# Selecting products two trips back, and the self term through the accumulator

## The diff under test

In the windows stage, TensorE does `edges(g-2)` in trip g in place of `edges(g-1)`, and the parts of the values have two buffers. The self term is no longer added by VectorE: a product of the 32-bit identity with the 128x512 self term opens the PSUM bank ahead of the messages, and ScalarE copies the finished bank out. The load of the self term is issued behind the eight message loads, and now waits for `picked` in place of `y`. Stores move one trip back.

```diff
-        v_part = parts_of(part_of(arena, SL, GT, KEY))
+        v_part = [parts_of(part_of(arena, SL, GT, KEY)) for _ in range(2)]
...
                     if g >= RING:
-                        sp.wait_ge(w["y"], g - RING + 1)
-                    sp.dma_start(x_in[b][:, :, :], self_of(g)).then_inc(x_loaded[b], 16)
-                    if g >= RING:
                         sp.wait_ge(w["picked"], g - RING + 1)
                     for k in range(GT):
                         sp.dma_start(chunk[b][0:CH, k, :], message[bass.ds(sp.snap(at[k]), CH), :]).then_inc(ch_loaded[b], 16)
+                    sp.dma_start(x_in[b][:, :, :], self_of(g)).then_inc(x_loaded[b], 16)
...
-                def finish(g):
-                    b = g % RING
-                    dve.wait_ge(w["o_ps"], g + 1)
-                    dve.wait_ge(x_loaded[b], x_before[b] + nth(g) * 16)
-                    if g >= RING:
-                        dve.wait_ge(stored[b], x_before[b] + (nth(g) - 1) * 16)
-                    nc.vector.tensor_tensor(y[b][:, :, :], x_in[b][:, :, :],
-                                            ps[o_bank[g % 2]][:, :].rearrange("p (k c) -> p k c", c=D),
-                                            ALU.add).then_inc(w["y"], 1)
...
                 def value_left(g):
                     dve.wait_ge(w["high"], g + 1)
+                    if g >= 1:
+                        dve.wait_ge(w["v"], g)
...
                         scans(g + 1)
-                    if g >= 1:
-                        finish(g - 1)
...
                     if g >= 2:
                         pe.wait_ge(w["y"], g - 1)
+                    pe.wait_ge(x_loaded[b], x_before[b] + nth(g) * 16)
+                    nc.tensor.matmul(ps[o_bank[c]][:, :], ident[:, :], x_in[b][:, :, :].rearrange("p k c -> p (k c)"),
+                                     start=True, stop=False)
                     for k in range(GT):
                         for n in range(PARTS):
                             last = nc.tensor.matmul(ps[o_bank[c]][:, D * k:D * k + D], pick[c][0:KC, k, :], chunk_p[b][0:KC, k, n, :],
-                                                    start=(k == 0 and n == 0), stop=False)
+                                                    start=False, stop=False)
...
                         permute(g + 1)
-                    if g >= 1:
-                        edges(g - 1)
+                    if g >= 2:
+                        edges(g - 2)
                     outer(g)
                     neighbours(g)
+                edges(WG - 2)
                 edges(WG - 1)
...
+                def finish(g):
+                    b = g % RING
+                    act.wait_ge(w["o_ps"], g + 1)
+                    if g >= RING:
+                        act.wait_ge(stored[b], x_before[b] + (nth(g) - 1) * 16)
+                    nc.scalar.activation(y[b][:, :, :], ps[o_bank[g % 2]][:, :].rearrange("p (k c) -> p k c", c=D),
+                                         ACT.Copy).then_inc(w["y"], 1)
...
                     act.wait_ge(w["v_ps"], g + 1)
-                    if g >= 1:
-                        act.wait_ge(w["o_ps"], g)
-                    nc.scalar.activation(v_part[:, :, 0, :], ps[v_bank][0:SL, :].rearrange("p (k c) -> p k c", c=D), ACT.Copy).then_inc(w["high"], 1)
+                    if g >= 2:
+                        act.wait_ge(w["o_ps"], g - 1)
+                    nc.scalar.activation(v_part[g % 2][:, :, 0, :], ps[v_bank][0:SL, :].rearrange("p (k c) -> p k c", c=D), ACT.Copy).then_inc(w["high"], 1)
...
                     relu(g)
                     if g >= 2:
-                        store(g - 2)
+                        finish(g - 2)
+                    if g >= 3:
+                        store(g - 3)
                     value_high(g)
```

More of the change, by code:

```diff
@@ L1464, in picks @@
                                             ALU.is_equal).then_inc(w["pick"], 1)
-                def finish(g):
-                    b = g % RING
-                    dve.wait_ge(w["o_ps"], g + 1)
-                    dve.wait_ge(x_loaded[b], x_before[b] + nth(g) * 16)
-                    if g >= RING:
-                        dve.wait_ge(stored[b], x_before[b] + (nth(g) - 1) * 16)
-                    nc.vector.tensor_tensor(y[b][:, :, :], x_in[b][:, :, :],
-                                            ps[o_bank[g % 2]][:, :].rearrange("p (k c) -> p k c", c=D),
-                                            ALU.add).then_inc(w["y"], 1)
                 def value_left(g):
                     dve.wait_ge(w["high"], g + 1)
+                    if g >= 1:
+                        dve.wait_ge(w["v"], g)
                     nc.vector.tensor_tensor(v_left[:, :, :], ps[v_bank][0:SL, :].rearrange("p (k c) -> p k c", c=D),
-                                            v_part[:, :, 0, :],
+                                            v_part[g % 2][:, :, 0, :],
                                             ALU.subtract).then_inc(w["left"], 1)
@@ L1483, in value_low @@
                     dve.wait_ge(w["mid"], g + 1)
-                    nc.vector.tensor_tensor(v_part[:, :, 2, :], v_left[:, :, :], v_part[:, :, 1, :],
+                    nc.vector.tensor_tensor(v_part[g % 2][:, :, 2, :], v_left[:, :, :], v_part[g % 2][:, :, 1, :],
                                             ALU.subtract).then_inc(w["v"], 1)
@@ L1525, in _ @@
                         scans(g + 1)
-                    if g >= 1:
-                        finish(g - 1)
                 value_left(WG - 1)
                 value_low(WG - 1)
-                finish(WG - 1)
             @block.tensor
@@ L1588, in edges @@
                         for n in range(PARTS):
-                            last = nc.tensor.matmul(ps[o_bank[c]][:, D * k:D * k + D], sel[c][:, k, :], v_part[:, k, n, :],
+                            last = nc.tensor.matmul(ps[o_bank[c]][:, D * k:D * k + D], sel[c][:, k, :], v_part[c][:, k, n, :],
                                                     start=False, stop=(k == GT - 1 and n == PARTS - 1))
@@ L1626, in value_high @@
                     act.wait_ge(w["v_ps"], g + 1)
-                    if g >= 1:
-                        act.wait_ge(w["o_ps"], g)
-                    nc.scalar.activation(v_part[:, :, 0, :], ps[v_bank][0:SL, :].rearrange("p (k c) -> p k c", c=D), ACT.Copy).then_inc(w["high"], 1)
+                    if g >= 2:
+                        act.wait_ge(w["o_ps"], g - 1)
+                    nc.scalar.activation(v_part[g % 2][:, :, 0, :], ps[v_bank][0:SL, :].rearrange("p (k c) -> p k c", c=D), ACT.Copy).then_inc(w["high"], 1)
                 def value_mid(g):
                     act.wait_ge(w["left"], g + 1)
-                    nc.scalar.activation(v_part[:, :, 1, :], v_left[:, :, :], ACT.Copy).then_inc(w["mid"], 1)
+                    nc.scalar.activation(v_part[g % 2][:, :, 1, :], v_left[:, :, :], ACT.Copy).then_inc(w["mid"], 1)
                 for g in range(WG):
@@ L1639, in _ @@
                     if g >= 2:
-                        store(g - 2)
+                        finish(g - 2)
+                    if g >= 3:
+                        store(g - 3)
                     value_high(g)
                 value_mid(WG - 1)
+                finish(WG - 2)
+                finish(WG - 1)
+                store(WG - 3)
                 store(WG - 2)
```

## The computation

```python
# layer 0: x <- x + (segment_sum(h[src] * w, dst) @ W_neigh + b) + h @ W_self.T
# layer 1:
seg_sum = jax.ops.segment_sum(edge_attr, row, num_segments=N)
seg_max = jax.ops.segment_max(edge_attr, row, num_segments=N)     # 0 where no edge
seg_mean = seg_sum / jnp.maximum(cnt, 1.0)
h = jnp.concatenate([seg_sum, seg_max, seg_mean, u[batch]], axis=1)
h = jax.nn.relu(h @ W1 + b1)
return x + (h @ W2 + b2)
```

## Where the time went without the edit

| what | value |
|---|---|
| time, median of 3 runs | 1773.02 us (1772.13 to 1776.54) |
| the profiled execution: time, span | 1769.93 us, 1768.0 us |
| busy over the whole span: TensorE, VectorE, ScalarE, GpSimd | 61%, 79%, 38%, 62% |
| window 1700 to 1730 us: TensorE busy, VectorE busy, ScalarE busy | 26.91, 26.60, 9.34 us of 30 |
| the same window: mean granted clock, DMA share | 0.86, 0.77 |
| 21 such windows from 1100 to 1730 us, mean busy: TensorE, VectorE, ScalarE | 27.02, 26.60, 9.27 us of 30 |
| mean granted clock of those windows, lowest and highest | 0.77, 0.89 |

### Its profile

The page is one execution under the profiler, slowest core; times in us unless marked ns, Lnnn a source line. Parts: engine busy times, 40 slices in busy tenths (PEclk is TensorE's granted clock), DMA queues, the critical chain, the costliest instruction groups (busy, mean ns, idle before and its releaser), DMA issues. The chain is left out here.

```text
span 1768.0 us, 39354 instructions
## 1 busy us (share of the span) xinstructions
PE 1081.4 (61%) x13658; PEld 933.2 (53%) x13659; DVE 1390.8 (79%) x3220; ACT 679.9 (38%) x1766; POOL 1104.8 (62%) x1407
## 2 busy tenths in 40 slices
PE   3266666666651023333333344898989998999996
PEld 2155555555551023332233333777877777777775
DVE  6599999999981056766667666888888988888886
ACT  2278888888840012222222221333333333333332
POOL 7777777777777777777777755444444444444440
PEclk9777788888865555555555556888788888878787
DMA  9944545454531053344432226878887878787882
GB/s 289 169 115 116 128 113 128 115 129 114 130 101 42 15 128 96 104 111 106 108 103 71 85 84 166 211 203 206 198 211 194 211 195 206 206 201 201 203 204 61
DMA packets 433690, 255.33 MB, mean 144 GB/s; under 512 B 373693, under 2 KB 381117, under 8 KB 432813
## 3 DMA queue, kind: packets, MB, share of 16 engines
q1 hardware_dynamic: 283198, 144.42, 33.7%
q0 software_dynamic: 46976, 72.79, 15.8%
q10 hardware_dynamic: 103312, 35.54, 8.0%
HBM read 164.15 MB, written 88.42 MB: 143 GB/s over the span
## 5 line engine op out<-in xcount | busy, mean ns | idle before, releaser
L850 POOL DMA_INDIRECT xg_all<-in_x_dram,idx_src x391 | 397.9, 1018 | 120.1 <-issue 118.9
L856 POOL DMA_INDIRECT by_win<-rows,idx_win x391 | 388.1, 993 | 128.1 <-issue 127.2
L1185 PE MATMUL ps<-ident,h 128*128 128x128 f32 x588 | 139.9, 384 | 279.0 <-DVE h L999 204.9
L1413 POOL DMA_DIRECT2D rows<-by_win x98 | 67.7, 691 | 353.9 <-DVE arena L1444 333.2
L1271 ACT ACTIVATE sq<-xc 128x512 f32<-128x512 f32 x147 | 92.6, 630 | 472.5 <-DVE xc L962 472.4
L1185 PEld LDWEIGHTS ps<-ident,h 128*128 128x128 f32 x588 | 94.7, 198 | 298.9 <-DVE h L999 218.2
L951 DVE TENSOR_REDUCE stat<-xg_all 128x8 f32<-128x512 f32 x49 | 33.4, 682 | 230.4 <-DMA xg_all<-in_x_dram,idx_src 230.3
L1418 POOL DMA_DIRECT2D rows<-flag_d x392 | 193.6, 501 | 12.2 <-issue 12.2
L1289 ACT ACTIVATE h<-xc,stat 128x64 f32<-128x64 f32 x784 | 196.3, 332 | 0.0
L1629 ACT ACTIVATE arena<-ps 96x512 bf16<-96x512 f32 x98 | 58.0, 592 | 332.9 <-PE ps L1568 238.1
L1568 PE MATMUL ps<-w_sb,arena 128*96 128x64 f32 x1568 | 184.1, 281 | 0.0
(11 more groups left out here) (209 smaller groups left out, 2580.4 us busy)
## 6 DMA issues: line engine op xcount, KB each, us to landing
rows<-message SPq DMA_DIRECT2D x784, 36.4 KB, 3.3
rows<-flag_d POOLq DMA_DIRECT2D x392, 72.0 KB, 3.6
rows<-s_d SPq DMA_DIRECT2D x98, 256.0 KB, 2.9
out_dram<-rows ACTq DMA_DIRECT2D x97, 256.0 KB
message<-m_row SPq DMA_DIRECT2D x48, 388.0 KB, 2.4
arena<-in_x_dram SPq DMA_DIRECT2D x70, 256.0 KB, 3.4
s_d<-arena SPq DMA_DIRECT2D x70, 256.0 KB, 2.2
zeros<-slot_d POOLq DMA_DIRECT2D x98, 144.0 KB, 3.3
```

Of the source, the lines that this page charges most:

```text
L850: nc.gpsimd.indirect_dma_start(out=xg[g % RX][:, t % GT, :], out_offset=None, in_=x, in_offset=bass.IndirectOffsetOnAxis(ap=idx_src[:, t:t ...
L856: nc.gpsimd.indirect_dma_start(out=by_win, out_offset=bass.IndirectOffsetOnAxis(ap=idx_win[0:parts, t:t + 1], axis=0), in_=rows[0:parts, t ...
L1185: last = nc.tensor.transpose(hT_of[n % 2][:, P * k:P * k + P], h[n % 2][:, 2 * k:2 * k + 2, :].rearrange("p a c -> p (a c)"), ident[:, :])
```

## Measured

Run time went down by 4.6%.

The kernel after takes 1690.92 us (median of 4 runs, 1689.98 to 1693.83) against 1772.58 us for the kernel before on the same chip. The ratio is 0.9538, with a 95% interval of 0.9519 to 0.9556: 81.7 us saved. The profiled execution of after has a span of 1689.0 us, 79.0 us less than before.

The account below looks back on a forecast made before the run. The prediction took TensorE to become the bound: 6.13 - 1.03 + 0.79 = 5.89 us a trip, plus 0.2 for transfers, giving 6.1. From 6.83 us over 97 trips, 71 us saved: 1702 us, range 1680 to 1785.

Parts of the forecast that it names:

- The rest of the 6.83 us is the clock, and it stays up if TensorE doesn't idle: Windows stage: trips take 6.83 us against 6.13 at full clock; without the idle stretch the clock was expected to stay up.
- the case that the clock falls regardless: Windows stage: clock falls as often whatever TensorE does, 7.1 us a trip, about 1800 us; chance of slower 0.18.
- Opening the loop removes the 1.03 us: Windows stage: selecting two trips back opens the TensorE, ScalarE and VectorE loop, so TensorE's 1.03 us wait a trip goes.
- The term of the sum that came out too small: TensorE's added 32-bit product of 512 columns in each windows trip, estimated at 0.79 us.
- The 0.2 us added for transfers: Windows trip: 0.2 us added to TensorE's 5.89 us, as transfers already took 0.8 of the DMA engines' time.
- VectorE's list without the addition: Windows trip: taking the 0.67 us addition off VectorE leaves it 5.46 us.
- The sum by trips: Windows stage: 97 trips going from 6.83 to 6.1 us, 71 us saved.

## Looking back

### Why the prediction was right

The main cause of the outcome: in the kernel before, TensorE waited 1.03 us in a trip for the low part of the values, the clock fell behind such waits, and over 520 us of the stage its mean was 0.82. With the change TensorE doesn't wait in that stretch and the clock is 1.00. Eight unused products put into that wait, and nothing else changed, brought the kernel from 1772.7 to 1706.9 us: 66 of the 82 us are the clock's. With the self term's product, ScalarE's copy and the new order of the loads, but the selecting products still one trip back, it took 1705.2 us; the opened loop takes off the last 14 us, as the kernel after's trip is 5.96 us and no longer the loop's 6.13 us.

- The forecast was 1702 us, in a range of 1680 to 1785, with 0.75 for faster; measured were 1690.9 us.
- "The rest of the 6.83 us is the clock, and it stays up if TensorE doesn't idle": this held. It was argued from three windows of 1 us only, and the case that the clock falls regardless, put at 1800 us, was the right one to fear; the kernel before with the unused products, at 1706.9 us and a clock of 1.00, rules it out. By the Trainium skill's "TensorE: Matmul & The Clock Gate", Part 1, "What's actually happening", the throttled state is the default and activity releases it; the traces agree, with 0.50 behind idle stretches and 1.00 from end to end of the stage where TensorE is always busy. The same page, "A second HAM failure mode: psum-queue depth-cycling", tells of a kernel that goes through PSUM banks, where short and frequent waits between groups of products make the clock swing between its levels. Here waits of 1.03 us in trips of 6.13 us did the same, though what TensorE waited for was the values and not a bank.
- "Opening the loop removes the 1.03 us": it did in the full change, for a reason that the prediction did not name. With selecting two trips back and the addition left on VectorE the kernel took 1852.2 us, slower than before, as TensorE waited 79.5 us in 520 us of the stage for VectorE to empty the bank. In the kernel after, ScalarE is idle for 0.34 us ahead of the end of the selecting products, starts the copy then and is over in 0.60 us, well within the W2 products. So ScalarE's copy empties the bank in time, and the loads no longer wait for an addition; the 0.67 us that it takes off VectorE bought nothing by themselves. With the product alone they turned into a wait of 0.69 us, and with the addition left on VectorE but moved forward, the undisturbed trip was 5.96 us too, VectorE's own list. That kernel took 1752.7 us, as late messages (20.7 us of waits in 520 us) and a clock of 0.90 lengthened its other trips.
- The term of the sum that came out too small is the identity product, estimated at 0.79 us and measured at 0.92 us. I read "x16" in the row of the W2 products as 16 products. The loop has 8: a 32-bit product stands in the trace as two instructions (the identity product, one in the program, has "x2"). So 512 columns, and not 1024, had taken 1.57 us, with a weight load for each 64. Read rightly, the row bounds the new product by 1.57 us from above, and a long product with one weight operand came out cheaper per column.
- The 0.2 us added for transfers did not come: the DMA share rose from 0.81 to 0.95, and no engine of the kernel after waited for a message long enough to be in the list of waits. The worry was sound all the same. In the kernel after without the identity product twelve trips of 5.35 us were enough to make the messages late, and it took 1689.1 us. The same trips show VectorE's list without the addition: 5.35 us, where 5.46 us was forecast.
- The errors in the product and in the transfers are opposite: 5.89 us and 0.2 us were forecast, 5.96 us measured, so part of the closeness of the sum is luck. The sum by trips was 71 us and came out at 76.4 us (6.83 to 6.04 us a trip; the mean is above 5.96 us as the first trips of the stage are longer, with a clock of 0.91 from 1090 to 1120 us). The stretch behind the last mask, which was left out, gave 2.8 us more.

### What to carry to other kernels

Before adding up what an engine's list costs, look at the granted clock in windows shorter than a trip: where it falls behind waits of TensorE, the time to be won is that of the low clock too, and work that fills the wait can be free or better. Here 0.92 us of extra product per trip, with the copy on ScalarE, saved 68 us, while taking it out of the final kernel saved nothing that could be measured, as the messages then came late and the clock fell behind the waits. When products are moved back by a trip, follow the PSUM bank as well as the operands: with two banks, who empties it, and where in that engine's list, decides whether the loop is opened or only moved. Follow the loads too: one that waits for an instruction moved back by a trip is issued a trip later. And count products by the loop, as a 32-bit product stands in the trace as two.

### What the runs showed of the hardware

- The clock does not simply follow TensorE's total idle time. In the stage from 1120 to 1640 us it was 0.82 with 50.4 us of idle time in the kernel before, but 0.90 with 61.5 us where the selecting was two trips back and the addition early, and 0.94 with 46.7 us in the kernel after without the identity product. In the last two the clock fell behind waits for late messages, the longest of them 1.5 and 2.6 us. What decides besides the sum was not settled.
- Where TensorE idled 4.1 or 9.7 us of the 520 us, the clock was 1.00 all through: a little waiting in every trip did it no harm. Nor did longer waits at once: in the kernel after without the identity product TensorE waited 0.60, 0.92, 0.69 and 1.26 us in four trips running, and the clock fell only behind the fifth wait, of 1.98 us, while in the kernel before it fell at 1408 us behind waits of 1.03 us.
- Unused products were better than free in one place (66 us won where they lay in a wait) and nearly worthless in another: 7.7 us won, 1752.65 to 1744.91 us, where they lay ahead of needed work, made the undisturbed trip 0.28 us longer and left the messages late.
- The DMA engines carried this stage at a share of 0.95 and 231 GB/s, against 0.81 and 203 GB/s before, with no message late. That is close to the limit: at 0.99 and 249 GB/s, with trips of 5.35 us, the messages came late after some twelve trips. Whether the DMA engines or the issuing of the loads is the limit there was not separated.
